# First attention of an eight-core kernel: one mask seed for the maxima of 16 heads, key halves in alternating order

## What was changed

The maxima now run through the 16 heads that share a slice of the queries, on one seeding of their four banks: the bank is seeded at heads 0 and 16 only, and every other head adds a step. In the exponentials, every second turn takes the key halves in the order 1, 0, so that its first half finds the banks as the turn before left them and goes on from there by a step; its other half is seeded and needs the whole head. Heads 4, 8, 12, 20, 24 and 28 therefore have two copies, a step and a whole one: 38 copies for 32. The last turn is seeded in both halves and keeps the order 0, 1. Mask seeds are 8 for the maxima (32 before) and 22 for the exponentials (32 before). Six copies are still made early. The rooms of the copies are now used in the order of the copies.

```diff
@@ -273,11 +273,23 @@
 EARLY_KEYS = 6
 
 
+
+STEPS = [(n, False) for n in range(HA)]
+COPIES = sorted(STEPS + [(n, True) for n in TURN_FIRST if n % CHUNK], key=lambda copy: copy[0])
+STEP_OF = {n: COPIES.index((n, False)) for n in range(HA)}
+WHOLE_OF = {n: COPIES.index((n, True)) for n in TURN_FIRST if n % CHUNK}
+
+
 def turn_of(n):
 
     turn = sum(first <= n for first in TURN_FIRST) - 1
     first = TURN_FIRST[turn]
     return turn, first, (*TURN_FIRST, HA)[turn + 1] - first
+
+
+def keys_in_turn(n):
+
+    return (1, 0) if turn_of(n)[0] % 2 and n < LAST_TURN else (0, 1)
 
 
...
@@ -325,13 +337,14 @@
 def order_of_attention_a():
 
 
-    order = [("own_keys", n) for n in range(EARLY_KEYS, 10)] + [("values",)] + [("own_keys", n) for n in range(10, HA)]
+    order = [("own_keys", c) for c in range(EARLY_KEYS, 10)] + [("values",)]
+    order += [("own_keys", c) for c in range(10, len(COPIES))]
     maxima = [("scores", n, pair) for n in range(HA) for pair in range(2)]
     order += [maxima.pop(0), ("busy", 5, 48)] + [("top", NT - 1, i) for i in range(8)]
     for t in range(NT):
         order += [maxima.pop(0), ("turn", t), ("busy", 5, 2)]
     order.append(("first_split",))
-    exps = [(n, keys) for turn, first in enumerate(TURN_FIRST[:-1]) for keys in range(2)
+    exps = [(n, keys) for turn, first in enumerate(TURN_FIRST[:-1]) for keys in keys_in_turn(first)
...
@@ -409,6 +423,12 @@
         signal(n) for n in ("own_keys_made", "v_aug_made", "mask_turned", "scores_done", "exp_in", "ex_made",
                             "weighted_done"))
     return a
+
+
+def key_factor(a, c):
+
+    n, whole = COPIES[c]
+    return a.own_head[:, n % CHUNK:n % CHUNK + 1] if whole else a.own_step[:, n:n + 1]
 
 
...
-                for n in range(HA):
-                    h, is_first = n % CHUNK, n in TURN_FIRST
-                    if is_first:
-                        s = nc.vector.tensor_copy(a.own_step[:, n:n + 1], p.own_head[:, h:h + 1])
-                    elif n - 1 in TURN_FIRST:
-                        end = turn_of(n)[1] + turn_of(n)[2] - n
-                        s = nc.vector.tensor_tensor(a.own_step[:, n:n + end], p.own_head[:, h:h + end],
-                                                    p.own_head[:, h - 1:h + end - 1], ALU.subtract)
+                for n in range(0, HA, CHUNK):
+                    nc.vector.tensor_copy(a.own_step[:, n:n + 1], a.own_head[:, 0:1])
+                    s = nc.vector.tensor_tensor(a.own_step[:, n + 1:n + CHUNK], a.own_head[:, 1:CHUNK],
+                                                a.own_head[:, 0:CHUNK - 1], ALU.subtract)
                 s.then_inc(a.own_step_made, 1)
 
...
-            n, = at
+            c, = at
             pool.wait_ge(p.stacked, 16 * 12)
             pool.wait_ge(a.own_step_made, 1)
             pool.wait_ge(p.sim_made, NT - 1)
-            pool.wait_ge(a.own_keys_made, n)
-            nc.gpsimd.tensor_scalar(a.early_keys[:, n, :], a.ks[:, n // CHUNK, :], a.own_step[:, n:n + 1], None,
+            pool.wait_ge(a.own_keys_made, c)
+            nc.gpsimd.tensor_scalar(a.early_keys[:, c, :], a.ks[:, COPIES[c][0] // CHUNK, :], key_factor(a, c), None,
                                     ALU.mult).then_inc(a.own_keys_made, 1)
 
...
@@ -1008,15 +1023,19 @@
     def nth_exp(n, keys, j):
 
         turn, first, heads = turn_of(n)
-        return 4 * first + 2 * (heads * keys + n - first) + j
+        return 4 * first + 2 * (heads * keys_in_turn(n).index(keys) + n - first) + j
 
     def nth_pair(n, keys):
 
         return LAST_EXP + 2 * (n - LAST_TURN) + keys
 
-    def own_keys(n):
-
-        i = (n - LAST_TURN) % N_KEYS
+    def goes_on(n, keys):
+
+        return n not in TURN_FIRST or (n % CHUNK and n != LAST_TURN and keys == keys_in_turn(n)[0])
+
+    def own_keys(c):
+
+        i = c % N_KEYS
         if i < EARLY_KEYS:
             return a.early_keys[:, i, :]
...
@@ -1050,15 +1069,15 @@
             s.then_inc(mask_turned, 1)
         elif kind == "scores":
             n, pair = at
-            pe.wait_ge(own_keys_made, n + 1)
+            pe.wait_ge(own_keys_made, STEP_OF[n] + 1)
             if n:
                 pe.wait_ge(maxes_made, nth_scores(n - 1, pair) + 1)
-            if n in TURN_FIRST:
+            if n % CHUNK == 0:
                 pe.wait_ge(a.mask_made, 2 * pair + 2)
                 for t in range(2 * pair, 2 * pair + 2):
                     nc.tensor.matmul(ps[:, t, :], k.ident_bf[:, :], a.mask[:, t, :], start=True, stop=True)
             for t in range(2 * pair, 2 * pair + 2):
-                s = nc.tensor.matmul(ps[:, t, :], a.qs[0:96, n // CHUNK, t * P:t * P + P], own_keys(n)[0:96, :],
+                s = nc.tensor.matmul(ps[:, t, :], a.qs[0:96, n // CHUNK, t * P:t * P + P], own_keys(STEP_OF[n])[0:96, :],
                                      start=False, stop=True, skip_group_check=True)
             s.then_inc(scores_done, 1)
         elif kind == "place":
@@ -1073,11 +1092,14 @@
             t, i = 2 * keys + j, nth_exp(*at)
             pe.wait_ge(*maxima_placed(n))
             pe.wait_ge(ex_made, i - 1)
-            if n in TURN_FIRST:
+            copy = STEP_OF[n]
+            if not goes_on(n, keys):
+                copy = WHOLE_OF.get(n, copy)
+                pe.wait_ge(own_keys_made, copy + 1)
                 pe.wait_ge(mask_t_made, NT)
                 nc.tensor.matmul(ps[:, EXP_BANKS[j], :], k.ident_bf[:, :], mask_t[:, t, :], start=True, stop=True)
             rows = 96 + (turn_of(n)[1] + turn_of(n)[2] - 1) % CHUNK + 1
-            nc.tensor.matmul(ps[:, EXP_BANKS[j], :], own_keys(n)[0:rows, t * P:t * P + P], a.qs[0:rows, n // CHUNK, :],
+            nc.tensor.matmul(ps[:, EXP_BANKS[j], :], own_keys(copy)[0:rows, t * P:t * P + P], a.qs[0:rows, n // CHUNK, :],
                              start=False, stop=True, skip_group_check=True).then_inc(exp_in, 1)
         elif kind == "last_exp":
             n, keys = at
@@ -1086,14 +1108,17 @@
             if not key_rooms:
                 key_mem.close()
                 key_rooms.append(sb(mem, "key_rooms", [P, N_KEYS - CHUNK, S]))
+            copy = STEP_OF[n]
             if n == LAST_TURN:
+                copy = WHOLE_OF[n]
+                pe.wait_ge(own_keys_made, copy + 1)
                 pe.wait_ge(mask_t_made, NT)
                 for t in range(2 * keys, 2 * keys + 2):
                     nc.tensor.matmul(ps[:, t, :], k.ident_bf[:, :], mask_t[:, t, :], start=True, stop=True)
             else:
                 pe.wait_ge(ex_made, nth_pair(n - 1, keys) + 1)
             for t in range(2 * keys, 2 * keys + 2):
-                s = nc.tensor.matmul(ps[:, t, :], own_keys(n)[:, t * P:t * P + P], a.qs[:, n // CHUNK, :],
+                s = nc.tensor.matmul(ps[:, t, :], own_keys(copy)[:, t * P:t * P + P], a.qs[:, n // CHUNK, :],
                                      start=False, stop=True, skip_group_check=True)
             s.then_inc(exp_in, 1)
...
                 n = 4 * group + column
                 s = nc.tensor.matmul(ps[32 * column:32 * column + 3 * GROUPS, OUT_BANK, :],
                                      v_aug[:, 2 * keys + j, n, :], values_of(n, keys, j),
-                                     start=(keys, in_chunk, j) == (0, 0, 0), stop=(keys, in_chunk, j) == (1, GROUPS - 1, 1))
+                                     start=(keys, in_chunk, j) == (0, 0, 0),
+                                     stop=(keys, in_chunk, j) == (keys_in_turn(n)[1], GROUPS - 1, 1))
             s.then_inc(weighted_done, 1)
         elif kind == "divide":
             t, = at
@@ -1191,7 +1217,7 @@
             act.wait_ge(exp_in, nth_pair(n, keys) + 1)
             nc.scalar.activation(room(n, keys), ps[:, 2 * keys:2 * keys + 2, :], ACT.Exp,
                                  scale=2.0 ** -0.5).then_inc(ex_made, 1)
-        elif kind == "weighted" and at[0] % GROUPS == GROUPS - 1 and at[1:] == (1, 1):
+        elif kind == "weighted" and at[0] % GROUPS == GROUPS - 1 and at[1:] == (keys_in_turn(4 * at[0])[1], 1):
             c = at[0] // GROUPS
             act.wait_ge(weighted_done, 4 * GROUPS * (c + 1))
...
-            if n >= N_KEYS:
-                pool.wait_ge(exp_in, nth_exp(n - N_KEYS, 1, 1) + 1)
-            nc.gpsimd.tensor_scalar(own_keys(n), a.ks[:, n // CHUNK, :], a.own_step[:, n:n + 1], None,
+            c, = at
+            pool.wait_ge(own_keys_made, c)
+            pool.wait_ge(v_aug_made, v_aug_so_far(c))
+            if c >= N_KEYS:
+                head = COPIES[c - N_KEYS][0]
+                pool.wait_ge(exp_in, nth_exp(head, keys_in_turn(head)[1], 1) + 1)
+            nc.gpsimd.tensor_scalar(own_keys(c), a.ks[:, COPIES[c][0] // CHUNK, :], key_factor(a, c), None,
                                     ALU.mult).then_inc(own_keys_made, 1)
-            own_keys_so_far[0] = n + 1
+            own_keys_so_far[0] = c + 1
 
     own_keys_so_far = [EARLY_KEYS]
 
-    def v_aug_so_far(n):
-        before = list(nth)[:list(nth).index(("own_keys", n))]
```

(21 more changed lines are left out.)

## The computation

```
x = x + _L0_attn_a_ref(_layernorm(x), ...)
# inside:
qkv = jnp.einsum('bsd,ed->bse', xn, Wqkv) + bqkv
q, k, v = heads(q), heads(k), heads(v)
scores = jnp.einsum('bhid,bhjd->bhij', q, k) / math.sqrt(HEAD_DIM)
scores = scores + mask[:, None, :, :]
attn = jax.nn.softmax(scores, axis=-1)
ao = jnp.einsum('bhij,bhjd->bhid', attn, v)
out = jnp.einsum('bsk,dk->bsd', ao.transpose(0, 2, 1, 3).reshape(B, S, K), Wout) + bout
return x + out
```

## Baseline

| what | before |
|---|---|
| median of 3 runs | 786.53 us (773.19 to 831.45) |
| the profiled execution, its own time | 772.26 us |
| its span, slowest core | 771.0 us |
| spans of the 8 cores | 760.7 to 771.0 us |
| PE busy | 725.4 us, 94% |
| DVE busy | 466.0 us, 60% |
| ACT busy | 426.4 us, 55% |
| POOL busy | 152.6 us, 20% |
| first attention, from the first seed to the last values | 285 to 428 us |
| mask seeds on PE (L1059, L1078, L1092) | 32, 28 and 4 |

### Its profile

How to read it: one execution, slowest core, us unless ns; L and a number is a source line. 1 busy time by engine, 2 the same in 40 slices (tenths; PEclk the granted TensorE clock), 3 DMA queues, 4 the chain that set the end, 5 groups by cost and what they waited for, 6 DMA issues and landing times.

```text
span 771.0 us, 11200 instructions; the slowest of 8 cores (760.7 to 771.0 us)
## 1 busy us (share of the span) xinstructions
PE 725.4 (94%) x4394; PEld 418.7 (54%) x4394; DVE 466.0 (60%) x899; ACT 426.4 (55%) x687; POOL 152.6 (20%) x104
## 2 busy tenths in 40 slices
PE   3699999999999998899998899999999997998998
PEld 2243434343433334444543388888886554547997
DVE  4868779979979968766660663333334444546333
ACT  1478898898888861566767352222222223545552
POOL 1000000000005019930000044322220310005552
PEclk9799999999999999999999988888888898999999
DMA  3013000000000000000000273222221195009400
GB/s 100 0 42 125 1 2 1 1 1 2 2 1 1 2 1 0 2 1 1 2 1 1 61 293 112 91 85 83 82 82 41 48 245 117 1 30 339 165 1 28
DMA packets 12486, 42.30 MB, mean 55 GB/s; under 512 B 3233, under 2 KB 4273, under 8 KB 11922
## 3 DMA queue, kind: packets, MB, share of 16 engines
q1 hardware_dynamic: 11858, 41.03, 17.1%
q10 hardware_dynamic: 576, 0.56, 0.3%
HBM read 37.05 MB, written 3.67 MB: 53 GB/s over the span
## 4 chain that ended last, share of the span: by engine, by line
PE 85%; DVE 8%; DMA 3%; ACT 2%; issue 1%; SPq 0%; POOL 0%; DVEq 0%; ACTq 0%
PE ps L660 20%; PE ps L1403 18%; PE ps L1413 9%; PE ps L675 7%; PE ps L1112 4%; PE ps L1061 4%; PE ps L1080 4%; PE ps L653 3%; PE ps L1703 3%; PE ps L1759 2%; PE ps L201 2%; DMA qk_sent<-qk_halves 1%; PE ps L1744 1%; DVE pair_in L782 1%; PE ps L1059 1%; DMA stack<-max_t_b 1%
## 5 line engine op out<-in xcount | busy, mean ns | idle before, releaser
L782 DVE TENSOR_SCALAR pair_in<-key_words,row_words 128x512 f32<-128x512 f32 x448 | 184.9, 490 | 20.4 <-PE ps L660 19.6
L870 ACT ACTIVATE pair_mid<-ps,row_bias 128x512 f32<-128x512 f32 x224 | 147.9, 688 | 34.6 <-PE ps L660 29.9
L660 PE MATMUL ps<-pair_in,w_hi 128*64 128x512 f16 x896 | 147.3, 393 | 2.9 <-DVE pair_in L782 2.8
L1143 DVE TENSOR_REDUCE maxes<-ps 128x2 f32<-128x1024 f32 x64 | 75.5, 1222 | 41.1 <-PE ps L1061 40.7
L660 PEld LDWEIGHTS ps<-pair_in,w_hi 128*64 128x64 f16 x896 | 51.9, 109 | 77.2 <-issue 16.8
L660 PE MATMUL ps<-pair_in,w_lo 128*64 128x512 f16 x448 | 89.3, 391 | 0.0
L1186 ACT ACTIVATE ex<-ps 128x512 f32<-128x512 f32 x112 | 61.5, 595 | 31.9 <-PE ps L1080 30.9
L1501 POOL TENSOR_TENSOR ffn_up_lo<-ffn_raw,ffn_up_hi 128x1024 fp32r<-128x1024 f32 x18 | 44.0, 2448 | 134.1 <-ACT ffn_up_hi L1475 134.1
L1443 DVE TENSOR_TENSOR ffn_inner<-ffn_silu,ps 128x512 f32<-128x512 f32 (+1 forms) x32 | 17.7, 554 | 82.7 <-PE ps L1403 80.3
L675 PE MATMUL ps<-pair_mid,w_slide 128*32 128x512 f32 x512 | 61.6, 598 | 0.0
L1454 DVE TENSOR_TENSOR ffn_down_lo<-ffn_raw,ffn_down_hi 128x512 fp32r<-128x512 f32 x32 | 42.0, 1316 | 31.9 <-ACT ffn_down_hi L1480 31.8
(11 more groups left out here) (245 smaller groups left out, 1223.3 us busy)
## 6 DMA issues: line engine op xcount, KB each, us to landing
ffn_raw<-in_w_ffn SPq DMA_DIRECT2D x32, 768.0 KB, 5.2
qk_sent<-qk_halves SPq DMA_DIRECT2D x4, 768.0 KB, 7.1
wb_qk<-in_wb_qk SPq DMA_DIRECT2D x1, 2048.0 KB, 13.4
stack<-qk_sent SPq DMA_DIRECT2D x8, 256.0 KB, 9.1
stack<-qk_sent SPq DMA_DIRECT2D x4, 384.0 KB, 8.0
lam_in<-in_lambdas SPq DMA_DIRECT2D x1, 1024.0 KB, 6.7
wb_v<-in_wb_v SPq DMA_DIRECT2D x1, 1024.0 KB, 15.0
wb_proj<-in_wb_proj SPq DMA_DIRECT2D x1, 1024.0 KB, 17.1
```

What stands on the lines that cost most here:

```text
L660: s = nc.tensor.matmul(ps[F2 * half:F2 * half + F2, bank + which, :], w_part[:, :], words.rearrange("p (s two) -> p s two", two=2)[:, :, o ...
L782: s = nc.vector.tensor_scalar(p.pair_in[:, (4 * n + i) % N_PAIR, :], p.key_words[:, :], p.row_words[:, row:row + 1], None, ALU.min)
L870: nc.scalar.activation(p.pair_mid[:, n % NG, which, :], ps[:, bank + which, :], ACT.Relu, bias=bias).then_inc(p.mid_made, 1)
L1143: nc.vector.tensor_reduce(maxes[:, 2 * pair:2 * pair + 2, n], ps[:, 2 * pair:2 * pair + 2, :], AX.X, ALU.max).then_inc(maxes_made, 1)
```

## Expected

It took PE's streaming to bound the first attention from 321 to 406 us. Exponential seeds 2.3 us plus maxima seeds 4.1 us less 1.0 us of waits gave 5.4 us off 773: 768 us, range 763 to 784.

## Measured

Change in run time: -1.1%.

The changed kernel took 765.28 us in the median of 4 runs (758.01 to 802.75), the kernel before 779.86 us in the median of 4 on the same chip (771.82 to 831.45). The medians hold a few executions in which one die ran slower; over the undisturbed ones the ratio is 0.9893, with a 95% interval from 0.9844 to 0.9941. That is 8.3 us less at 772 us, with 4.6 to 12 us inside the interval. The profiled execution took 764.81 us.

The account below looks back on a forecast made before the run.

Parts of the forecast that it names:

- the level of 768 us: Whole kernel: 5.4 us off 773 us, the lowest time before, predicted as 768 us; within 2%: 0.90.
- PE sets the pace in the stretch of the heads: First attention, 321 to 406 us: PE busy without a gap, 14.00 of 14 us, VectorE and ScalarE about 9.
- Maxima seeds, 18 at 0.225 us, 4.1 us: PE-bound stretch: 18 maxima seeds left out (second pair of turn 2, all of turns 3, 5, 6, 7) save 4.1 us.
- Exponential seeds, ten at 0.23 us, 2.3 us, and 1 us of all the gain handed back in waits for ACT: PE-bound stretch: all ten exponential seeds left out save 2.3 us; exponential matmuls waiting for ScalarE take back 1 us in all.
- eight places behind scores without a seed: Exponential matmuls behind two seedless score steps: some eight more places wait for ScalarE, 0.12 us each, 1 us in all.
- Nothing from the six seeds in or at the edge of the opening: Opening: VectorE takes nine maxima back to back and PE has filler, so six maxima seeds left out count nothing.
- Six more copies of the keys on POOL, 9.9 us, are free: POOL: six more key copies, 1.65 us each, count as free; POOL idles afterwards, last heads' scores come some 60 us later.
- The size as a whole: First attention: seeds left out save 2.3 + 4.1 us, waits return 1.0 us, so 5.4 us in all.

## Review

### Why the prediction was right, and where its terms were off

The prediction gave 768 us, 5.4 us below the lowest time before, and nine chances in ten for a difference within 2%. Measured were 765.28 us and a ratio of 0.9893 (0.9844 to 0.9941). The main cause of the outcome is that 28 of the 34 mask seeds left out stood where PE streams without a gap, from 320 to 406 us. The stretch that holds this part, from the first to the last exponential seed, took 95.4 us before and 89.6 us after, in all eight cores. Another 0.6 us came from the opening ahead of it.

That the level of 768 us came out is in part luck. It starts from 773 us, the lowest of three times that reached up to 831 us. On another chip the kernel before took 764.84 us in the median of 15 runs, and the changed kernel took 758.01 us and 757.51 us at its fastest on two chips, below the 763 us at which the forecast range began. What the argument carries is the difference.

- **PE sets the pace in the stretch of the heads.** Right from 320 us on; in the 6 us before, PE also waits for DVE. PE was busy 14.00 of 14 us before and after, DVE and ACT some 9 to 10 us. With the 24 maxima seeds alone left out, the stretch was 90.9 us; with the ten exponential seeds alone, 94.0 us. 4.5 and 1.4 us add up to 5.9 us, and both together gave 5.8 us.
- **Maxima seeds, 18 at 0.225 us, 4.1 us.** Right for these 18. With the maxima's part of the change alone the stretch was 4.5 us shorter; the rest of that, some 0.4 us, is the first pair of head 8, which stands at the start of the stretch and was counted at nothing. The Trainium skill, "TensorE: Matmul & The Clock Gate", section "Part 1: The HAM clock gate", measures 215.7 ns from start to start for 512 columns at the full clock. By that figure 18 seeds would be an estimated 3.9 us; the trace's own 0.225 us is a little above it and meets the run.
- **Exponential seeds, ten at 0.23 us, 2.3 us, and 1 us of all the gain handed back in waits for ACT.** The sum of the two nearly holds (1.3 us forecast, 1.4 us found), but the place of the loss was wrong. The prediction laid the loss on eight places behind scores without a seed, at 0.12 us. With the maxima's part alone nothing was lost. Some 0.9 us are lost where the exponential seeds go: two of them covered a wait of the exponential matmuls for ACT, and 1.50 us with them became 1.23 us without, so two seeds of 0.46 us bring 0.27 us, at five places. Weight loads of exponential matmuls waited for ACT 21 times in the stretch before and 26 times after.
- **Nothing from the six seeds in or at the edge of the opening.** This step failed: they gave 1.0 us. DVE's nine maxima do run back to back there, but the first exponentials wait for a step that PE takes only after two further pairs of scores with their seeds. From the first of these seeds to that step PE took 2.39 us; without the seeds it took 1.78 us. With the four seeds of head 4 put back alone, the opening was 27.8 to 27.9 us again, as before, instead of 27.2 us. The other two of the six, at head 8, stand right behind a wait of PE for DVE's maxima, with two scores behind them: 1.06 us with the seeds, 0.70 us without.
- **Six more copies of the keys on POOL, 9.9 us, are free.** Right. With all 64 seeds back and the 38 copies kept, the stretch took 95.2 to 95.4 us and the kernel 0.9986 (0.9976 to 0.9996) of its time. POOL waited 6.13 us for a room and began its first feed-forward piece at 350.35 us, and no stretch of the trace was longer for it.
- **The size as a whole.** Forecast 5.4 us, found 5.8 + 0.6 = 6.4 us in the first attention, 156.7 us before and 150.3 us after; the 1.0 us between them is what the six seeds gave. The timed gain of 8.3 us (4.6 to 12 us) holds that.
- **What the times hold beside it.** With the maxima's part alone 7.0 us were timed, and 5.0 us of them lie in the first attention. Some 1.0 us is there with only the copies changed too, on the same chip, without a reason found. The rest lies behind the first attention. Measured from the first feed-forward matmul to the last one of its kind, across both feed-forward blocks and the second attention, every core took 313.9 to 314.1 us with the maxima's part alone. With only the copies changed four cores took 314.9 to 315.1 us and two 312.8 us. All these were granted 0.81 of full speed in the later part. They differ in how many short pieces at half clock (1.2 GHz) they hold besides: one in each core of the first, and two or none in the cores of the second. Why the number differs stays open, and no run shows it as a gain of the change.

### What to carry to other kernels

Where PE streams without a gap, a matmul left out is worth its streaming time, 0.225 us for 512 columns here and not the 0.38 us of its record, unless it stood where PE would otherwise wait: then it is worth only what it exceeds the wait by (0.27 us for two). Look in the chain before the change at the pairs of matmuls without such a seed: they already show the wait (0.59 us for a pair that takes 0.46 us behind a seed). In a stage that another engine paces, ask what stands in PE's queue between that engine's last result and the step that releases the next stage. Work added on an idle engine in advance of its use (six copies, 9.9 us on POOL) was free here even though it gained waits of its own.

### What the runs showed of the hardware

The 6.4 us of this change are small beside what the granted clock does later in the program, and it differs from core to core. From the first to the last matmul of the line that opens the feed-forward block (L1403 before, L1430 or L1431 in the others; both blocks and the second attention lie between), cores took 297.7 to 298.8 us, 312.8 to 316.1 us or 319.3 to 322.8 us, with the same work. Two cores of one die in one execution, core 0 and then core 3 of the kernel with only the copies changed, busy time by stretch:

```profile
580.00:620.00 40.00, 37.40 (x113) 20.64 (x111) 18.44 (x21) 9.48 (x17) 8.20 (x5) 0.99 0.77 197
620.00:740.00 120.00, 115.65 (x859) 89.70 (x860) 54.60 (x89) 59.92 (x111) 36.93 (x15) 0.96 0.27 86
```

```profile
439.00:580.00 141.00, 138.88 (x619) 112.35 (x618) 66.74 (x80) 51.17 (x76) 43.45 (x20) 1.00 0.36 118
580.00:750.00 170.00, 165.61 (x929) 116.34 (x928) 70.52 (x106) 70.42 (x127) 45.37 (x21) 0.81 0.37 107
```

Core 3 was granted 0.81 of full speed in the mean from 580 us on, and core 0 0.96 to 0.99; what core 0 lacks are two short pieces at half clock. Their spans were 761.1 and 743.7 us. The Trainium skill, "TensorE: Matmul & The Clock Gate", section "Part 1: The HAM clock gate", names such a third level, 13/16 or 81.2% of the 2.4 GHz, as a limit that takes the whole die. The level agrees with this trace; that it takes the whole die does not, as cores 0 and 3 share one.

A second, smaller thing: in the traces of the kernel before and of the changed one nearly every core shows one short piece at half clock (1.2 GHz) between the first mask seed and the feed-forward block, and it costs some 1.1 us wherever it falls. In other traces more cores go without: with the four seeds of head 4 put back, five of eight. In core 3 of the kernel before it falls at 299 us, behind a stretch in which PE waited for DVE's mask (0.77 of 3 us busy from 296 to 299 us):

```profile
299.00:301.00 2.00, 2.00 (x9) 1.16 (x8) 0.24 (x1) 0.00 (x0) 1.91 (x2) 0.50 0.00 0
```

That is why an opening reads 27.8 or 28.8 us before, and 27.2 or 28.3 us after: compare cores with the same clock in the stretch, or the traces of two kernels show 1.1 us that neither of them owns.
